# Exchanging the halves of a query's rope rows by two DMAs instead of two engine copies

### What is the reference?

```python
def _apply_rope(x, cos, sin):
    x1 = x[..., 0::2]
    x2 = x[..., 1::2]
    r1 = x1 * cos - x2 * sin
    r2 = x1 * sin + x2 * cos
    return jnp.stack([r1, r2], axis=-1).reshape(x.shape)
...
q_pe = _apply_rope(q_pe, cos[None, :, None, :], sin[None, :, None, :])
...
scores = (jnp.einsum('bshd,bthd->bhst', q_nope, k_nope) + jnp.einsum('bshd,btd->bhst', q_pe, k_pe)) * scale
scores = jnp.where(causal[None, None], scores, jnp.finfo(scores.dtype).min)
probs = jax.nn.softmax(scores, axis=-1)
out = jnp.einsum('bhst,bthd->bshd', probs, v).reshape(b, s, NH * V_DIM)
```

### What does the change do?

Both exchange copies of the 62 heads go: the ACTIVATE of line 688 and the VectorE copy of line 968. In their place ScalarE issues two DMAs from `qf` to `qv`, each of 32 rows of 4 KB, and GpSimd waits on one semaphore that both raise by 16. The first head of each batch keeps its copies; only a count of its wait is adapted.

```diff
         def exchange(n, a):
 
             act.wait_ge(q_copied, n + 1)
-            act.activation(qv[a][LOW_HALF, :], qf[HIGH_HALF, :], ACT.Copy).then_inc(q_swapped, 1)
+            act.dma_start(qv[a][LOW_HALF, :], qf[HIGH_HALF, :]).then_inc(q_exchanged, 16)
+            act.dma_start(qv[a][HIGH_HALF, :], qf[LOW_HALF, :]).then_inc(q_exchanged, 16)
...
             pool.wait_ge(q_ready, n)
-            pool.wait_ge(q_swapped, n + 1)
-            pool.wait_ge(q_swapped_dve, n - b)
+            pool.wait_ge(q_exchanged, n * 32 - 32 * b)
...
-        def exchange(n, a):
-
-            dve.wait_ge(q_copied, n + 1)
-            dve.tensor_copy(qv[a][HIGH_HALF, :], qf[LOW_HALF, :]).then_inc(q_swapped_dve, 1)
-
...
         def pair(b, p, first, last):
             for e in range(NE):
                 largest(b, p, e)
-                if e == 0 and not first:
-                    exchange(head_no(b, p, 1), 1)
-                if e == 1 and first:
-                    exchange(head_no(b, p, 1), 1)
-                if e - 1 == Q_SLOT[0] and not last:
-                    exchange(head_no(b, p + 1, 0), 0)
```

More of the change, by code:

```diff
@@ L277, in build @@
     rope_step, rotate_step = sem("rope_step"), sem("rotate_step")
-    q_swapped_dve = sem("q_swapped_dve")
+    q_exchanged = sem("q_exchanged")
     half_filled, half_copied, half_swapped, half_ready = map(sem, (
@@ L954, in rotate @@
             for n, (c, count, swapped, ready) in enumerate(((1, b + 1, half_swapped, half_ready),
-                                                            (0, b * NH + 1, q_swapped, q_ready))):
+                                                            (0, b + 1, q_swapped, q_ready))):
                 rotate_chain.start(b * 2 + n)
```

### What does the profiler show before the change?

The page is one execution under the profiler, slowest core; times in us unless marked ns, Lnnn a source line. Parts: engine busy times, 40 slices in busy tenths (PEclk is TensorE's granted clock), DMA queues, the critical chain, the costliest instruction groups (busy, mean ns, idle before and its releaser), DMA issues.

```text
span 1471.2 us, 35638 instructions
## 1 busy us (share of the span) xinstructions
PE 1241.6 (84%) x12848; PEld 760.2 (52%) x12848; DVE 1083.6 (74%) x1826; ACT 986.5 (67%) x1901; POOL 778.5 (53%) x408
## 2 busy tenths in 40 slices
PE   6797887888888887999986788888888888799996
PEld 4344554555555554444553455555555555544553
DVE  6548888888888888245577788888888888724555
ACT  6438888888998998011125889988998999701111
POOL 2108999996777774011112777767676767301111
PEclk9759999999999999999998999999999999899999
DMA  8459988888887889500100798888888788850000
GB/s 280 147 174 192 162 185 160 184 174 162 158 163 153 163 155 154 184 1 15 71 22 15 137 157 163 162 157 159 160 156 163 153 163 155 151 177 1 15 14 29
DMA packets 631411, 196.62 MB, mean 134 GB/s; under 512 B 612800, under 2 KB 618048, under 8 KB 630464
## 3 DMA queue, kind: packets, MB, share of 16 engines
q1 hardware_dynamic: 631360, 195.94, 64.0%
HBM read 37.36 MB, written 7.50 MB: 30 GB/s over the span
## 4 chain that ended last, share of the span: by engine, by line
issue 35%; POOL 22%; DVE 16%; ACT 12%; PE 10%; SPq 3%; DMA 1%; DVEq 0%; POOLq 0%; ACTq 0%
DVE nmax L948 7%; ACT ps L714 6%; POOL work L506 5%; POOL work L504 5%; POOL work L508 4%; ACT work L721 4%; POOL work L510 3%; DVE big L988 2%; DVE work L1004 2%; PE ps L1222 2%; PE ps L1218 1%; PE ps L1256 1%; SPq L383 1%; SPq L380 1%; DVE work L968 1%
## 5 line engine op out<-in xcount | busy, mean ns | idle before, releaser
L1004 DVE SCALAR_TENSOR_TENSOR work<-ps,work 128x1024 f16<-128x1024 f32 (+1 forms) x320 | 356.2, 1113 | 100.7 <-ACT work L721 98.4
L714 ACT ACTIVATE ps<-ps,nmax 128x512 f32<-128x512 f32 (+7 forms) x512 | 365.1, 714 | 70.5 <-DVE nmax L948 67.9
L948 DVE TENSOR_REDUCE nmax<-ps 128x1 f32<-128x512 f32 (+7 forms) x512 | 367.0, 748 | 40.7 <-PE ps L1260 40.2
L1256 PE MATMUL ps<-akT,work 128*128 128x512 f16 (+3 forms) x768 | 253.3, 330 | 89.3 <-POOL work L510 56.9
L721 ACT ACTIVATE work<-ps 128x1024 f16<-128x1024 f32 (+1 forms) x320 | 300.4, 939 | 37.5 <-ACT ps L714 3.0
L1300 PE MATMUL ps<-lat,work 128*128 128x64 f16 x2304 | 237.6, 194 | 62.8 <-DVE big L988 50.3
L503 POOL TENSOR_TENSOR work<-work,sin_d 64x1024 f32<-64x1024 f32 x62 | 145.9, 2353 | 261.9 <-DVE work L968 173.5
L1300 PEld LDWEIGHTS ps<-lat,work 128*128 128x128 f16 x2304 | 209.4, 98 | 95.6 <-issue 78.5
L1259 PE MATMUL ps<-akT,work 128*128 128x512 f16 (+3 forms) x768 | 252.0, 328 | 0.0
L1260 PE MATMUL ps<-akT,work 128*128 128x512 f16 (+3 forms) x768 | 251.7, 328 | 0.0
L1302 PE MATMUL ps<-lat,work 128*128 128x64 f16 x2304 | 237.9, 194 | 0.0
(11 more groups left out here) (157 smaller groups left out, 2101.8 us busy)
## 6 DMA issues: line engine op xcount, KB each, us to landing
work<-work SPq DMA_TRANSPOSE x640, 3.2
big<-in_x SPq DMA_DIRECT2D x4, 1024.0 KB, 6.6
big<-in_wot SPq DMA_DIRECT2D x8, 512.0 KB, 4.4
work<-in_wot SPq DMA_DIRECT2D x8, 512.0 KB, 5.1
work<-in_x SPq DMA_DIRECT2D x8, 512.0 KB, 5.2
work<-split_weights SPq DMA_DIRECT2D x2, 2048.0 KB, 14.2
out<-work SPq DMA_DIRECT2D x8, 512.0 KB, 2.8
work<-split_weights SPq DMA_DIRECT2D x2, 1184.0 KB, 8.2
```

The source lines that it names most:

```text
L714: ins = act.activation(scores_of(e)[:, lo:hi], scores_of(e)[:, lo:hi], ACT.Exp, bias=nmax[:, k:k + 1], accum_out=rsum[:, a, i:i + 1])
L948: ins = dve.tensor_reduce(nmax[:, k:k + 1], scores_of(e)[:, lo:hi], AX_X, ALU.max, negate=True)
L1004: dve.scalar_tensor_tensor(out=parts[j][:, cols:2 * cols], in0=scores_of(e)[:, 0:cols], scalar=PSCALE, in1=parts[j][:, 0:cols], op0=ALU.mu ...
L1256: pe.matmul(out, qh[a][:, at], akT_h[:, 2, keys], start=True, stop=False)
```

### How long did it take before?

| | |
|---|---|
| median of 3 runs | 1473.59 us (1457.89 to 1478.59) |
| profiled execution | 1473.07 us, span 1471.2 us |
| PE busy | 1241.6 us (84%) |
| DVE (VectorE) busy | 1083.6 us (74%) |
| ACT (ScalarE) busy | 986.5 us (67%) |
| POOL (GpSimd) busy | 778.5 us (53%) |
| chain that ended last, share of POOL / DVE / ACT / PE | 22% / 16% / 12% / 10% |
| 390 to 442 us: DVE, ACT, POOL busy | 44.66, 47.54, 36.89 of 52.00 us |
| 390 to 442 us: mean share of the DMA engines | 0.85 |

### Faster or slower?

The edit cost 11.5% of the run time.

The kernel became slower: 1634.37 us (1630.68 to 1637.95, 4 runs) against 1465.74 us before in the same comparison (1457.64 to 1478.59, 4 runs), ratio 1.1155, interval 1.1085 to 1.1224. The profiled execution took 1630.68 us, with a span of 1628.9 us where it was 1471.2.

The account below looks back on a forecast made before the run. The prediction took a loop through GpSimd as the limit: steps 11.27, copy 1.02, landing 3.2 and handover 0.1 us make 15.6 us a head, about 0.7 more, so 62 heads add about 45 us, to 1520 us (range 1485 to 1590).

Parts of the forecast that it names:

- the loop through GpSimd: Where the change acts, GpSimd's five steps of 11.27 us plus 3.69 us idle were said to pace a head at 14.96 us.
- 0.87 us of slack: Between GpSimd being free at 408.56 and the query's copy beginning at 409.43: at most 0.87 us to hide the delay.
- the freed engine time: Per head, 1.05 us off ScalarE and 0.69 us off VectorE, of which almost nothing was expected back.
- the landing: Between query copy and GpSimd's start, two 128 KB transfers replace 1.80 us: estimated 3.2 us, 1.4 us more than before.
- the handover falls to 0.1 us: In the GpSimd loop's sum for each head, some 0.1 us of handover was counted.
- The rival: Both transfers land in 2.0 us, 0.2 above before, slack takes most, time about 1475 us; chance of within 2%: 0.27.

### Why was the prediction wrong?

The main cause: GpSimd starts a head's rotation 4.59 us after the query's copy in the mean, where it was 1.95 us, because it waits for two DMAs to land in a loop that had under 1 us of slack. Five steps of 11.27 us, the copy of 1.02 us, that start and a handover (from GpSimd's end to the next copy) make up each head's period, and the period went from 14.97 to 17.41 us. With the engine copies kept, no DMA, and one more GpSimd step that delayed the start to 4.38 us, the kernel took 1591.5 us against 1473.35: the late start alone reproduces 118 of the 169 us. With the same DMAs moving rows that nobody waits for, and the exchange left out, it took 1522.15 us, 112 us less than with the wait. The 51 us that the late start leaves were not taken apart; by the periods, 17.41 against 16.95 us, some 28 of them lie in a start and a handover that were later still.

**Right for the kernel after, not for the one before: the loop through GpSimd sets the pace.** The prediction took the loop's length as steps, copy, landing and 0.1 us of handover. Heads in which the DMAs landed early bear it out: with a start of 3.0 us and the copy right behind GpSimd the period was 15.4 us. But it had called the kernel before paced by this loop too. There the copy came 0.73 us after GpSimd's end in the mean, and in 53 of 60 heads ScalarE had been at work right up to it; and with the exchange left out altogether, and the start down to 0.27 us, the period was still 14.77 us. So another path, which no run names, held a head to some 14.8 us. The 0.87 us of slack that the prediction allowed covers this, and its sum did not suffer from it.

**Right: the freed engine time is worth next to nothing.** With neither copies nor DMAs the kernel took 1460.69 us against 1469.17, ratio 0.9935. The prediction booked 1.05 us per head saved on ScalarE, though, and not even that is free: issuing the two DMAs holds ScalarE's queue for 0.56 and 0.62 us, 1.18 in all, which the busy time doesn't count.

**Wrong: the landing.** The prediction's step was "I estimate 3.2 us", from a 160 KB store that landed in 2.0 us and transposes that took 3.2. Measured from the copy's end to GpSimd's start were 4.59 us in the mean, from 3.0 to 7.1. For one DMA the estimate was close: from its own issue the first of a pair landed after 3.3 us in the median, the second after 3.8. GpSimd needs the later of the two, though, and the second is issued 0.6 us after the first. And both depend on the transposes beside them: in the 19 heads in which none had been issued in the last 1.1 us before the copy ended, the start came at 3.20 us in the mean, in the other 41 at 5.23. With half of the transposes left out it came at 3.47 us in the mean. The Trainium skill, in "DMA: Bandwidth & Descriptors", section "Queues, rings and completion order", says that each DMA engine takes turns among the queues that have work for it; the run with half the transposes agrees, with its 1.1 us. The bytes count as well: DMAs of 8 KB in place of 128 KB took 0.9 us off, and still left 3.67 us. The Trainium skill, in the same "DMA: Bandwidth & Descriptors", section "Rules for kernel authors", says that transfers under 64 KB pay mostly overhead; the run with 8 KB agrees, with 3.67 against 4.59 us. The two changes were not tried together, so 1.1 and 0.9 us are not to be added. The top of the prediction's range, 1590 us, stood for transfers of 4.4 us; the mean lay above that.

**Wrong: that the handover falls to 0.1 us.** With the loop on GpSimd, the copy was expected right behind GpSimd's end. It was so in most heads (median 0.1 us), but the mean was 0.53 us: in 20 of 60 heads the copy came over 0.3 us after GpSimd's end, 1.46 us in the mean, and in each of these ScalarE had been at work right up to it. The rows point to TensorE's clock. While GpSimd waits, TensorE idles; it had stood 4.02 us when its scores began at 425.50, and the granted clock from 425 to 431 us was 0.72, where it was 1.00 from 390 to 442 us before the change. Scores at the lower level come late, and so does the ScalarE work that is queued ahead of the next copy. The run with half the transposes tells this from the idling itself: after idle times of 3.16, 3.12 and 3.19 us TensorE was granted 1.00, 0.72 and 0.51 for the next 6 us, and the copy came 0.09, 1.66 and 2.80 us late. At 2.8 us on every second head of its steady pairs, that run took 1587.58 us in spite of its earlier starts.

The sum then: 0.7 us a head were predicted, 45 us in all (its own terms, 15.59 less 14.96 us, give 0.63 us and 39). Against its 15.6 us a head, the landing adds 1.4 us (4.59 less 3.2) and the handover 0.4 us, which makes the 17.4 us measured.

**The rival** that both DMAs land in the 2.0 us of the store did not occur in any head: the earliest start was 3.0 us after the copy.

Left open: how much of the shortest start of 3.0 us is issue, flight or signalling, beyond the 1.2 us of issue that the queue shows. A single DMA for both halves, and DMAs issued from another queue, were not tried.

### What carries over to other kernels?

A small DMA in place of an engine copy should be costed from its issue to the waiter's next instruction, in the neighbourhood where it will run, and set against the slack of the loop that waits for it: here 1.8 us of copies gave way to 3.0 to 7.1 us, with under 1 us of slack. Copies that look like saved work may lie in pauses; what they are worth at most is seen by leaving the step out altogether, which here gave 0.65%. A late link in a loop can be paid twice, where TensorE idles meanwhile and its clock falls.

### What was not expected of the hardware?

Two DMAs from ScalarE's queue lengthened not only their own landing. Of the 22 transposes that SyncE began to issue 0.6 to 2 us after the first DMA of a pair, 15 took 1.89 to 2.06 us to issue (2.00 us at 443.63 in the kernel after); in the kernel before, 618 of 640 took 1.2 to 1.3 us. With nobody waiting for them, the DMAs and their issue cost 61 us (1522.15 against 1460.69 us without them), though their queue held the DMA engines for only 6.3% of the span. In that kernel the transposes' queue looks like the limit: SyncE waited for ScalarE's parts 3 times, against 44 times without the DMAs, and TensorE waited 82.3 us for transposes to land, against 11.9 us.

A transpose issued less than 1.1 us before the copy's end went with a start 2.0 us later when the DMAs moved 128 KB each (5.23 against 3.20 us), but only 0.16 us later when they moved 8 KB (3.71 against 3.55 us). Why the bytes make that difference was not tested.
